# A graph-attention layer with residual and norm: row sums a step sooner, and their row spread through device memory

### What does this kernel compute?

```python
# x (8, 2048, 512) f32, adj (8, 2048, 2048) int32, W (512, 512), a (1024, 1)
Wh = h @ W
s_i, s_j = Wh @ a[:512, 0], Wh @ a[512:, 0]
e = leaky(s_i[:, :, None] + s_j[:, None, :])          # slope 0.2
e = where(adj > 0, e, -9e15)
attention = softmax(e, axis=1)
h_prime = einsum('bij,bjf->bif', attention, Wh)
out = layernorm(x + leaky(h_prime), axis=-1)
```

### Which lines change?

The sums of a batch are taken in the last step of the batch two back (two tiles) and in steps 4 to 7 of the batch ahead (3, 3, 4 and 4 tiles; for batch 1 four in each step). The 16 columns of s_i and the column of the largest row sum of |x|, which sets the scale of x, are written to device memory by one transfer of 4-byte elements in step 8, and read back into all 128 partitions by another in step 9. The scales are computed in step 10. `si`, `s2` and the scales have two buffers each. The parts in bf16, the transposes, the matmuls with ones, the copies out of PSUM and the copy from the next row to the current one are gone.

```diff
-    SUMS = {4: (0, 1, 2), 5: (3, 4, 5), 6: (6, 7, 8), 7: (9, 10, 11), 8: (12, 13, 14, 15)}
-    SPREADS = {6: 0, 7: 1, 8: 2, 9: 3, 10: 4}
+    SUMS_AHEAD = (0, 1)
+    SUMS = {4: (2, 3, 4), 5: (5, 6, 7), 6: (8, 9, 10, 11), 7: (12, 13, 14, 15)}
+    SUMS_0 = {4: (0, 1, 2, 3), 5: (4, 5, 6, 7), 6: (8, 9, 10, 11), 7: (12, 13, 14, 15)}
+    ROW_OUT, ROW_IN, SCALE = max(SUMS) + 1, max(SUMS) + 2, max(SUMS) + 3
+    COLS = STEPS + 1
...
+    row = nc.dram_tensor("row", (COLS * P,), f32, kind="Internal").ap()
...
-        si = sb("si", [P, N])
-        si_next = sb("si_next", [P, N])
+        spread_row = sb("spread_row", [P, 2, COLS * P])
+        si, row_max = spread_row[:, :, 0:N], spread_row[:, :, N:COLS * P]
+        columns = sb("columns", [P, COLS])
+        s1, l1max = columns[:, 0:STEPS], columns[:, STEPS:COLS]
+        s2 = sb("s2", [P, 2, STEPS])
...
+        def sums(b, l):
+            if l == LAST - 1:
+                return [(b + 2, t) for t in SUMS_AHEAD] if follows(b + 1) else []
+            return [(b + 1, t) for t in (SUMS if b else SUMS_0).get(l, ())] if follows(b) else []
...
-                        wait(sp, resid_done, b - 1, STEPS, 0)
+                        wait(sp, resid_done, b - 2, STEPS, STEPS - RING + t + 1)
...
+            def write_row(b):
+                wait(sp, scale_part, b, 3, 1)
+                wait(sp, row_in, b - 1, 16, 0)
+                sp.dma_start(row.rearrange("(t p) -> p t", p=P), columns[:, :], allow_slow_non_contiguous=True).then_inc(row_out, 16)
+            def read_row(b):
+                wait(sp, row_out, b - 1, 16, 16)
+                wait(sp, rect_done, b - 1, STEPS, 0)
+                wait(sp, max_read, b - 1, 1, 0)
+                sp.dma_start(spread_row[:, b % 2, :],
+                             row.rearrange("(o n) -> o n", o=1).to_broadcast([P, COLS * P])).then_inc(row_in, 16)
...
+                if l == ROW_OUT and follows(b):
+                    write_row(b + 1)
+                if l == ROW_IN and follows(b):
+                    read_row(b + 1)
...
-                if follows(b):
-                    for t in SUMS.get(l + 1, ()):
-                        load_stat(b + 1, t)
-                if l == LAST - 1 and follows(b + 1):
-                    for t in SUMS[FIRST]:
-                        load_stat(b + 2, t)
+                for stat in sums(b, l + 1) if l + 1 < LAST else sums(b + 1, FIRST):
+                    load_stat(*stat)
...
-                nc.tensor.transpose(aux_b, part_of.rearrange("p i t -> p (i t)"), ident_b[:, :]).then_inc(parts_turned, 1)
...
-                nc.tensor.matmul(aux[:, :], ones_b[:, :], part_row[:, :, :], start=True, stop=True).then_inc(spread_done, 1)
...
-                nc.vector.tensor_copy(si[:, :], si_next[:, :])
-                nc.vector.tensor_copy(s2[:, :], s2_next[:, :]).then_inc(switched, 1)
...
+                if l == SCALE and follows(b):
+                    scales(b + 1)
```

More of the change, by code:

```diff
@@ L87, in graph_attention_resnorm @@
         junk_d = sb("junk_d", [P, 2, D], bf16)
-        s1 = sb("s1", [P, STEPS])
-        s2_next = sb("s2_next", [P, STEPS])
-        s2 = sb("s2", [P, STEPS])
+        columns = sb("columns", [P, COLS])
+        s1, l1max = columns[:, 0:STEPS], columns[:, STEPS:COLS]
+        s2 = sb("s2", [P, 2, STEPS])
         l1 = sb("l1", [P, STEPS])
@@ L93, in graph_attention_resnorm @@
         small = sb("small", [P, 16])
-        l1max, xmax, xinv = (small[:, c:c + 1] for c in range(3))
-        xscale, unscale_cur, unscale = (small[:, c:c + 1] for c in range(5, 8))
+        xmax, xinv = (small[:, c:c + 1] for c in range(2))
+        xscale, unscale = [small[:, c:c + 1] for c in (4, 5)], [small[:, c:c + 1] for c in (6, 7)]
         wmax, wtop, winv, wscale, wunit = (small[:, c:c + 1] for c in range(9, 14))
@@ L132, in graph_attention_resnorm @@
         junk_a = pb("junk_a", [P, 2, D])
-        aux_b = aux[0:PR, 0:P // 2].bitcast(bf16)
         turned = junk_a[:, :, :].rearrange("p s d -> p (s d)").bitcast(bf16)
@@ L189, in graph_attention_resnorm @@
         sums_act = sem("sums_act")
[L190 to L193, removed]
+        row_out = sem("row_out")
+        row_in = sem("row_in")
         spread_done = sem("spread_done")
@@ L198, in graph_attention_resnorm @@
         scale_done = sem("scale_done")
-        switched = sem("switched")
-        unscale_done = sem("unscale_done")
         block = ctx.enter_context(nc.Block())
-        LEAD = {s.name: 1 for s in (hleaky_done, main_done, bn_done, rstd_part, norm_done, resid_done,
-                                    parts_turned)}
+        LEAD = {s.name: 1 for s in (hleaky_done, main_done, bn_done, rstd_part, norm_done, resid_done)}
         LEAD.update({s.name: 16 for s in stored})
@@ L246, in follows @@
             return 0 <= b < B - 1
-        def spreads(b, l):
-            return SPREADS.get(l) if follows(b) else None
+        def sums(b, l):
+            if l == LAST - 1:
+                return [(b + 2, t) for t in SUMS_AHEAD] if follows(b + 1) else []
+            return [(b + 1, t) for t in (SUMS if b else SUMS_0).get(l, ())] if follows(b) else []
         def ends(b, l, after):
@@ L403, in _ @@
             load_adj(0, 12)
-            for t in SUMS[FIRST]:
-                load_stat(1, t)
+            for stat in sums(0, FIRST):
+                load_stat(*stat)
             run(sp, step)
@@ L424, in _ @@
             nc.gpsimd.memset(ident[:, :], 0.0).then_inc(const_made, 1)
-            nc.gpsimd.memset(ones_b[:, :], 1.0).then_inc(const_made, 1)
-            nc.gpsimd.memset(own[:, :, :], 0.0).then_inc(const_made, 1)
             nc.gpsimd.memset(half[:, :], -0.5).then_inc(const_made, 1)
-            pool.wait_ge(const_made, 4)
+            pool.wait_ge(const_made, 2)
             nc.gpsimd.affine_select(out=ident[:, :], in_=ident[:, :], compare_op=ALU.not_equal, fill=1.0,
                                     base=0, pattern=[[-1, P]], channel_multiplier=1).then_inc(const_made, 1)
[L431 to L435, removed]
-            nc.gpsimd.tensor_copy(ident_b[:, :], ident[:, :]).then_inc(const_made, 1)
[L438 to L452, removed]
+            pool.wait_ge(const_made, 3)
+            nc.gpsimd.tensor_copy(ident_b[:, :], ident[:, :]).then_inc(const_made, 1)
             def step(b, l):
-                if spreads(b, l) in range(GROUPS):
-                    parts(b + 1, SPREADS[l])
                 e = ends(b, l, 1)
@@ L518, in sum_first @@
                     nc.scalar.activation(junk_a[:, t % 2, :], x_first(t), ACT.Abs, accum_out=l1[:, t:t + 1]).then_inc(sums_act, 1)
-            def take_spread(b, k):
-                wait(act, spread_done, b, GROUPS + 1, k + 1)
-                nc.scalar.activation(si_next[:, GT * P * k:GT * P * (k + 1)], aux[:, :], ACT.Copy).then_inc(spread_read, 1)
             def take_spread_first(k):
                 act.wait_ge(spread_done, k + 1)
-                nc.scalar.activation(si[:, GT * P * k:GT * P * (k + 1)], main[k][:, :], ACT.Copy).then_inc(spread_read, 1)
+                nc.scalar.activation(si[:, 0, GT * P * k:GT * P * (k + 1)], main[k][:, :], ACT.Copy).then_inc(spread_read, 1)
             def rectify(b, t):
@@ L535, in rectify @@
                     act.wait_ge(sums_vec, STEPS + t + 1)
-                else:
-                    wait(act, switched, b - 1, 1, 1)
-                nc.scalar.activation(score_of(b, t), si[:, :], ACT.Prelu, bias=s2[:, t:t + 1],
+                elif t == 0:
+                    wait(act, row_in, b - 1, 16, 16)
+                    wait(act, sums_vec, b, 2 * STEPS, 2 * STEPS)
+                nc.scalar.activation(score_of(b, t), si[:, b % 2, :], ACT.Prelu, bias=s2[:, b % 2, t:t + 1],
                                      alpha=ALPHA).then_inc(rect_done, 1)
@@ L585, in split_x @@
                     wait(act, scale_done, pb_, 1, 1)
-                nc.scalar.activation(x_parts[:, pt % 2, 0, :], value, ACT.Copy, scale=xscale).then_inc(xhi_done, 1)
+                nc.scalar.activation(x_parts[:, pt % 2, 0, :], value, ACT.Copy, scale=xscale[pb_ % 2]).then_inc(xhi_done, 1)
             def keep_first(b, it):
@@ L597, in scale_rows @@
                 if it == 0:
-                    wait(act, unscale_done, b, 1, 1)
-                nc.scalar.activation(acc[:, it, :], acc[:, it, :], ACT.Prelu, scale=unscale,
+                    wait(act, scale_done, b, 1, 1)
+                nc.scalar.activation(acc[:, it, :], acc[:, it, :], ACT.Prelu, scale=unscale[b % 2],
                                      alpha=ALPHA).then_inc(hleaky_done, 1)
@@ L622, in step @@
                         split_x(*x_tile)
-                if spreads(b, l - 1) in range(GROUPS):
-                    take_spread(b + 1, SPREADS[l - 1])
                 if real(b, l, RECT):
@@ L627, in step @@
                 rows(l, 0)
-                if follows(b):
-                    for t in SUMS.get(l, ()):
-                        sum_tile(b + 1, t)
+                for stat in sums(b, l):
```

(64 more changed lines are left out.)

### Where does the old version spend its time?

One profiled execution on the slowest core, in us unless ns is written; L12 is line 12 of the kernel. 1 busy time (PEld: TensorE's weight loads), 2 busy tenths in 40 slices (PEclk: granted clock), 3 DMA queues, 4 the chain that ended last, 5 costly groups with the idle time before them and its releaser, 6 DMA issues.

```text
span 1746.0 us, 24314 instructions
## 1 busy us (share of the span) xinstructions
PE 1702.8 (98%) x7866; PEld 770.5 (44%) x7866; DVE 1508.3 (86%) x2345; ACT 1261.1 (72%) x1580; POOL 510.1 (29%) x465
## 2 busy tenths in 40 slices
PE   5999999999999999999999999999999999999998
PEld 3444444444444444444444444444444444444443
DVE  8989889798897989889897997979989699896748
ACT  7877579766797757976578766886669776697535
POOL 0003137120471305603065120741127310271002
PEclk9999999999999999999999999999999999999999
DMA  8998779977799777988779877897778987698415
GB/s 278 212 248 214 167 185 261 250 201 197 201 261 237 206 184 209 266 234 204 189 215 269 220 192 206 218 265 213 197 187 246 241 220 175 193 261 228 94 36 169
DMA packets 604654, 368.90 MB, mean 211 GB/s; under 512 B 407920, under 2 KB 538992, under 8 KB 604528
## 3 DMA queue, kind: packets, MB, share of 16 engines
q1 hardware_dynamic: 604528, 367.36, 80.0%
HBM read 235.14 MB, written 33.55 MB: 154 GB/s over the span
## 4 chain that ended last, share of the span: by engine, by line
PE 80%; DVE 7%; DMA 5%; issue 4%; ACT 3%; SPq 0%; DVEq 0%; ACTq 0%; POOLq 0%; POOL 0%
PE main L790 21%; PE main L792 21%; PE main L791 21%; PE proj L759 17%; DMA xt<-x_parts 2%; DVE prob_lo L987 1%; ACT acc L606 1%; DMA adj_sb<-in_adj 1%; DVE acc L1044 1%; DVE score L977 1%; DVE junk_d L899 1%; ACT acc L599 1%; DVE mask L1016 1%; DMA out_y<-acc 0%; DVE val_lo L999 0%
## 5 line engine op out<-in xcount | busy, mean ns | idle before, releaser
L790 PE MATMUL main<-val_hi,prob_hi 128*128 128x512 f16 x2032 | 770.5, 379 | 0.0
L792 PE MATMUL main<-val_hi,prob_lo 128*128 128x512 f16 x2032 | 770.1, 379 | 0.0
L791 PE MATMUL main<-val_lo,prob_hi 128*128 128x512 f16 x2032 | 770.1, 379 | 0.0
L759 PE MATMUL proj<-w_hi,xt 128*128 128x512 f16 x1024 | 328.2, 382 | 11.4 <-DVE val_lo L999 6.0
L987 DVE TENSOR_TENSOR prob_lo<-score,prob_hi 128x2048 f16<-128x2048 f32 x124 | 283.2, 2284 | 55.5 <-ACT prob_hi L561 55.5
L792 PEld LDWEIGHTS main<-val_hi,prob_lo 128*128 128x128 f16 x2032 | 198.8, 98 | 239.8
L790 PEld LDWEIGHTS main<-val_hi,prob_hi 128*128 128x128 f16 x2032 | 198.8, 98 | 237.6 <-issue 0.3
L791 PEld LDWEIGHTS main<-val_lo,prob_hi 128*128 128x128 f16 x2032 | 198.9, 98 | 235.9 <-issue 0.3
L1044 DVE TENSOR_TENSOR acc<-main,acc 128x512 f32<-128x512 f32 x384 | 260.6, 679 | 44.8 <-PE main L792 42.6
L977 DVE CUSTOM_DVE_ANT_0 score<-mask_t,score 128x2048 f32<-128x2048 bf16 x124 | 286.1, 2308 | 0.0
L561 ACT ACTIVATE prob_hi<-score 128x2048 f16<-128x2048 f32 x124 | 235.9, 1902 | 58.8 <-PE main L792 58.7
(11 more groups left out here) (101 smaller groups left out, 1384.5 us busy)
## 6 DMA issues: line engine op xcount, KB each, us to landing
adj_sb<-in_adj SPq DMA_DIRECT2D x256, 512.0 KB, 4.8
x_ring<-in_x SPq DMA_DIRECT2D x240, 256.0 KB, 5.2
x_sb<-in_x SPq DMA_DIRECT2D x123, 256.0 KB, 5.3
out_y<-acc SPq DMA_DIRECT2D x28, 768.0 KB, 3.9
out_y<-acc SPq DMA_DIRECT2D x21, 512.0 KB, 3.1
mask_t<-mask SPq DMA_TRANSPOSE x248, 3.3
prob_hi<-in_x SPq DMA_DIRECT2D x3, 1024.0 KB, 9.8
xt<-x_parts SPq DMA_TRANSPOSE x128, 3.8
```

What stands on the lines that cost most here:

```text
L759: last = nc.tensor.matmul(proj[:, :], xt[:, pt % 2, side, k * P:(k + 1) * P], r_[:, k, :], start=(k == 0 and n == 0), stop=(k == KT - 1 an ...
L790: nc.tensor.matmul(main[k][:, :], ph, val_hi[:, first + j, :], start=(j == 0), stop=False)
L791: nc.tensor.matmul(main[k][:, :], ph, val_lo[:, first + j, :], start=False, stop=False)
L792: last = nc.tensor.matmul(main[k][:, :], pl, val_hi[:, first + j, :], start=False, stop=(j == GT - 1))
```

### How long did it take before?

| | before |
|---|---|
| time, median of 3 runs | 1743.32 us |
| the profiled execution: its own time | 1747.83 us |
| the profiled execution: span | 1746.0 us |
| TensorE (PE) busy | 1702.8 us, 98% |
| VectorE (DVE) busy | 1508.3 us, 86% |
| ScalarE (ACT) busy | 1261.1 us, 72% |
| GpSimd (POOL) busy | 510.1 us, 29% |
| matmul with ones of the row (L743) | x28, 385 ns of one |
| transpose of its parts (L738) | x28, 221 ns of one |
| masked copy `part_row` (L929), on VectorE | 402 ns of one |
| copy of the next row into `si` (L963), on VectorE | 1228 ns of one |

### What did the forecast say?

TensorE was taken to bound the kernel: 1743.3 less 20.6 us of its work plus 11 us of VectorE's lateness gave 1733.7; as some lateness may be hidden, the forecast was 1733 us, range 1724 to 1742.

### Faster or slower?

Run time went up by 3.7%.

The changed kernel takes 1808.65 us (median of 4 runs, 1805.73 to 1811.14) against 1744.18 us for the kernel before beside it: a ratio of 1.0366, 95% interval 1.0352 to 1.038. It is 64 us slower where 1733 us was forecast.

The account below looks back on a forecast made before the run.

Parts of the forecast that it names:

- The spare step: Row through memory, steps 8 to 10: a step passes between write, read and use, so nothing counted on the path.
- this way to the other side: SyncE's turn_x queues behind loads, small-packet write delays transposes: 2 to 3 us more per batch, 1750 us; slower: 0.09.
- What TensorE no longer has to do: Five steps per batch with the old row spreading: 2.94 us per batch off TensorE, 20.6 us in seven batches.
- VectorE's lateness: Sums before val_lo, 14 tiles for 12: val_lo late by 1.2 us in six batches, 3.7 in the first, 11 in all.
- the slack of 1.6 us: Kernel before, near step 8: VectorE ends val_lo at 1010.3, TensorE needs the last near 1011.9.
- the two sums in the last step of the batch before: Two tiles' sums taken ahead, claimed to fall where VectorE has slack and cost nothing.
- SyncE's order: SyncE queues turn_x behind loads waiting for the step's last sum; part of the 1750 us case; slower: 0.09.

### Why was the prediction wrong?

**The main cause: the write in pieces of 4 bytes.** The kernel became 64 us slower because the write of the row's numbers to device memory, 2176 pieces of 4 bytes in each of seven batches, held up the transfers issued behind it. The prediction counted 2176 pieces at the mean of all packets, 37 ns each, so 5 us on 16 engines, with a step of time to spare, and put nothing on the path. This step failed. The write landed after 15.4 us (median of seven), about 0.11 us for each of the 136 pieces of an engine if they are spread evenly, and the transfers issued right behind it landed 14 to 19 us after their issue instead of 3 to 5. With those numbers written as 128 pieces of 68 bytes the kernel took 1743.97 us, level with the kernel before, and the write landed in 2.1 us (the numbers then stand in another order in the row, so that run shows the time alone). With nothing but such a write added to the kernel before, the time rose by 44.9 us, and with 1024 pieces by 24.0 us.

The spare step counted for the row alone. The prediction asked when the row itself is needed, not what stands behind it in the same queues: SyncE's loads of adj and x and the transpose xt of a tile of x, which TensorE needs 14.1 us after the write's issue. TensorE stood 9.2 us in the batch followed in the trace, the worst of the seven, and then ran at half its clock for a while, which added 1.7 us to the first projection. The prediction had named this way to the other side, small pieces delaying the transposes, but priced it at 2 to 3 us per batch with a small chance; steps 8 to 11 lost 7.6 to 10.8 us in each batch.

The Trainium skill, "DMA: Bandwidth & Descriptors", under Specifications, says that transfers under 512 bytes make the DMA engine read, modify and write. Whether that is what happens here no run shows; the 68-byte pieces are under that size too and landed in 2.1 us, so a size under 512 bytes is not by itself what costs 15 us. At 4 bytes a piece the time grew with the number of pieces. Whether as many larger pieces, or as many at addresses further apart, would cost the same no run shows. The same page, under "Queues, rings and completion order", says that each engine takes its descriptors in ring order, and the trace agrees as far as it goes: in the batch followed, a transpose of the mask that was issued 1.6 us ahead of the write landed in 4.4 us, the same as with the larger pieces, and the loads issued after the write took 18 us and more.

**What TensorE no longer has to do: right.** The prediction took 20.6 us off TensorE for the transposes and matmuls that spread the row. In the kernel before, steps 4 to 11 lose 23.3 us of TensorE's time, 2.7 us of it to two irregular batches; in the changed kernel these instructions are gone, and with the larger pieces steps 8 to 11 lose 0.0 us.

**VectorE's lateness: right mechanism, wrong size.** The prediction said that 14 tiles of sums for 12 before the end of step 7 make val_lo, the low part of a value tile, late by 1.2 us in six batches and 3.7 us in the first, 11 us in all. Steps 4 to 7 lost 21.3 us in the changed kernel. With the larger pieces they lost 24.4 us, 2.7 in the first batch and 2.6 to 5.2 in the others, so nothing of the saving is left. In the batch followed in the trace, with the larger pieces, the loss is 3.8 us: 2.2 us more work of VectorE, 2.1 us of later start against TensorE, and 0.9 us less time on TensorE's side, less the slack of 1.6 us, make 3.6. The term left out is the later start, 1.3 us in the mean of the last six batches and 0.2 us in the first. The first batch lost less than forecast, because VectorE begins step 4 there 3.0 us ahead of TensorE's projection, against 1.4 us in the batch from which the prediction took its slack. The prediction said that the two sums in the last step of the batch before cost nothing. They did cost 0.9 us of start, but saved more: with the larger pieces and all sums in steps 4 to 7 the kernel took 1754.78 us, 10.8 us more than with two tiles ahead. The other part of the late start, 1.2 us in the batch followed, comes with a store of the output that ScalarE waits for; why it lands later is open.

**SyncE's order: not a cause.** The prediction feared that SyncE issues the transpose of x behind loads that wait for the last sum. TensorE does wait for that transpose, in the projections of steps 6 and 7, but with it issued first the kernel with the larger pieces became 7.7 us slower, 1751.63 us. VectorE, busy without a pause, was the one that TensorE waited for in the end, and the wait taken in one piece brought the granted clock down to 0.50.

### What carries over to other kernels?

Price a transfer of pieces of a few bytes by their number, not by its bytes or by the mean packet of a trace whose packets are of another kind, and ask what is issued behind it on the same queues, not only when its own data are needed. Here the mark of such a transfer was a view in which the DMA engines are little busy while every load is late. Before work is taken from the engine that bounds a kernel, look at the slack of the next one: VectorE had 1.6 us here, and 2.9 us per batch off TensorE gave nothing once the sums were packed tighter. No run took the one without the other.

### What did the runs show of the hardware?

- A write of 2176 pieces of 4 bytes (8.5 KB) to device memory landed after 15.4 us in the median, 13.5 to 18.8 us in seven batches. The same bytes in 128 pieces of 68 landed after 2.1 us.
- Loads and a transpose issued right behind the 4-byte pieces landed after 14.1 to 19.4 us, where they took 3 to 5 without such a write.
- The profile's busy share does not show it: 0.23 in the stretch in which loads of 512 KB took 18.4 us for 4.6.
- The landing of such a load is not in proportion to the pieces: 4.6 us with none, 13.8 us with 1024, 16.0 us with 2176.
- Waiting in one piece cost TensorE more than the same wait in several. In one idle stretch of 3.6 us (1013.1 to 1016.7 us) the granted clock fell to 0.50, and it stayed there to 1022 us. Where the idle time of the same batch came in parts of 0.7 to 1.8 us the clock stayed at 1.00.
